# Edge stage of a graph network: gathered rows added by VectorE in place of an identity product on TensorE

**Profiler page.** One profiled execution on the slowest core, in us unless ns is written; L12 is line 12 of the kernel. 1 busy time (PEld: TensorE's weight loads), 2 busy tenths in 40 slices (PEclk: granted clock), 3 DMA queues, 4 the chain that ended last, 5 costly groups with the idle time before them and its releaser, 6 DMA issues. The chain is left out here.

```text
span 3811.5 us, 91343 instructions
## 1 busy us (share of the span) xinstructions
PE 3352.7 (88%) x23502; PEld 2442.5 (64%) x23503; DVE 1470.4 (39%) x4278; ACT 1267.9 (33%) x4012; POOL 853.5 (22%) x928
## 2 busy tenths in 40 slices
PE   4789999999988899896899999999968877788887
PEld 3466767777754444343699999998845555555555
DVE  6777877777720400002543111112332333333333
ACT  5567777878820400001432221113311111111111
POOL 2000000000020000000000000002267777777775
PEclk8999999999999999998799999999978889898998
DMA  3012223333389097985143222224323333333332
GB/s 66 0 50 67 73 79 100 101 101 115 103 211 249 16 231 182 228 199 140 34 133 108 82 77 75 75 75 111 83 70 78 78 80 79 76 78 78 80 79 67
DMA packets 120074, 382.02 MB, mean 100 GB/s; under 512 B 33166, under 2 KB 74620, under 8 KB 106026
## 3 DMA queue, kind: packets, MB, share of 16 engines
q1 hardware_dynamic: 90958, 324.81, 31.5%
q0 software_dynamic: 25664, 51.90, 6.1%
q10 hardware_dynamic: 3154, 1.60, 0.2%
HBM read 294.59 MB, written 83.62 MB: 99 GB/s over the span
## 5 line engine op out<-in xcount | busy, mean ns | idle before, releaser
L2291 POOL DMA_INDIRECT edge_rows<-src_table,src_idx x784 | 758.8, 968 | 240.0 <-issue 238.8
L709 ACT ACTIVATE build_scaled<-build_lanes,w (+1 forms) x1132 | 420.9, 401 | 225.3 <-DVE build_lanes L664 168.0
L781 PE MATMUL build_ps<-build_keys,build_scaled 128*128 (+1 forms) x2264 | 488.6, 297 | 1.0 <-ACT build_scaled L709 0.4
L1133 PE MATMUL prop_ps<-prop_rows,y 125*128 125x500 f32 (+1 forms) x1050 | 408.7, 546 | 50.2 <-DMA prop_rows<-adj_rows 43.3
L664 DVE TENSOR_SCALAR build_lanes<-key_id,lane,one_w 128x128 f16 (+1 forms) x1132 | 388.3, 343 | 134.4 <-PE build_ps L781 61.3
L773 PE MATMUL build_ps<-build_keys,build_lanes 128*128 (+1 forms) x1132 | 341.1, 301 | 93.4 <-issue 43.3
L2435 ACT ACTIVATE edge_act<-edge_ps 128x512 f32<-128x512 f32 x196 | 117.1, 597 | 888.3 <-PE edge_ps L2393 888.3
L666 DVE TENSOR_SCALAR build_keys<-key_id,key,win_base 128x300 f16 (+2 forms) x1132 | 406.0, 359 | 0.8 <-issue 0.5
L2393 PE MATMUL edge_ps<-edge_rows,ident 128*128 128x512 f32 x392 | 265.2, 764 | 116.6 <-DMA edge_rows<-src_table,src_idx 116.0
L2407 PEld LDWEIGHTS edge_ps<-edge_hot,edge_act 128*128 128x128 f32 x1760 | 267.1, 227 | 155.7 <-issue 155.4
L1133 PEld LDWEIGHTS prop_ps<-prop_rows,y 125*128 125x128 f32 x1050 | 188.2, 191 | 269.5 <-issue 196.0
(11 more groups left out here) (368 smaller groups left out, 4728.0 us busy)
## 6 DMA issues: line engine op xcount, KB each, us to landing
prop_rows<-adj_rows SPq DMA_DIRECT2D x85, 1367.2 KB
cnt_panels<-build_cnt SPq DMA_DIRECT2D x50, 683.6 KB
adj_rows<-build_adj_t SPq DMA_DIRECT2D x25, 1367.2 KB
n<-cnt_panels SPq DMA_DIRECT2D x40, 683.6 KB
orders_panel<-cnt_panels SPq DMA_DIRECT2D x40, 683.6 KB
edge_dst_row<-dst_rows SPq DMA_DIRECT2D x196, 125.0 KB
h<-cnt_panels SPq DMA_DIRECT2D x20, 683.6 KB
prop_rows<-adj_rows SPq DMA_DIRECT2D x85, 158.7 KB
```

The lines of the kernel that those rows point to most:

```text
L709: a.activation(places.wide(places.scaled[s], r), places.narrow(places.lanes[s], r, 1), ACT.Copy, scale=g.w12[:, bass.ds(t, 1)]).then_inc(s ...
L781: last = pe.matmul(ps[:, weight_bank(j), 0:KW[j % 2]], places.narrow(places.scaled[s], r, i), moving, start=False, stop=False, skip_group_ ...
L1133: last = pe.matmul(ps[:, c, 0:n * B], (y[0:B] if h else g.h)[:, row, 0:D], rows[row % R][:, b0 * B:(b0 + n) * B], start=at == 0, stop=at = ...
L2291: pool.indirect_dma_start(rows[s][:, i, :], None, dr.table, bass.IndirectOffsetOnAxis(ap=g.src_idx[:, t:t + 1], axis=0)).then_inc(s_rows[s ...
```

**Timings so far.**

| | us |
|---|---|
| median of three runs | 3821.32 |
| profiled execution, its own time | 3813.31 |
| its span | 3811.5 |
| edge stage in it, first gather to the last sum added | 2782 to 3791 |
| from 3300 to 3500: PE, DVE, ACT, POOL busy | 159.8, 63.8, 23.3, 152.4 of 200 |
| granted clock of TensorE from 2800 to 3800, by stretches | 0.82 to 0.91 |

**Reference program.**

```python
m_in = jnp.concatenate([h[src], h[dst], edge_attr], axis=1)
msg = jax.nn.relu(m_in @ msg_w1 + msg_b1) @ msg_w2 + msg_b2
agg = jax.ops.segment_sum(msg, dst, num_segments=h.shape[0])
```

**Modification.** VectorE adds the gathered rows to PSUM's sums and writes `act[s]`; the identity product is gone, and ScalarE's ReLU works on `act[s]` in place. `hot_t` has a buffer for each slot (before: two, used in turn), `hot` and the bank of the sums have one (before: two). `hot_t` is made with `scalar_tensor_tensor` against a broadcast tensor in place of `tensor_scalar` against a value per partition, three groups ahead in place of two. The bounds of the block loops are stored as two numbers instead of one packed number. `s_pre[s]`, on which the gathers wait, is now raised by VectorE's add.

```diff
-                    v.tensor_scalar(hot_t[:, bass.ds(side(n), 1), :].rearrange("p a k -> p (a k)"), dst_row[s][:], g.block_base[0:B, bass.ds(d, 1)], lane[0:B, :],
-                                    ALU.add, ALU.is_equal).then_inc(s_hot_t, 1)
+                    v.scalar_tensor_tensor(hot_t[s][:], dst_row[s][:], g.block_base[0:B, bass.ds(d, 1)],
+                                           lane[0:B, :].to_broadcast([B, W]), ALU.add,
+                                           ALU.is_equal).then_inc(s_hot_t[s], 1)
...
             def sums(r, s):
                 def one(d):
-                    n = added.next()
-
-                    v.wait_ge(s_sum, n)
-                    v.scalar_tensor_tensor(hot[:, bass.ds(side(n), 1), :].rearrange("p a (t k) -> p (a t) k", k=B), bc(g.dst[:, bass.ds(r * (SLOTS * GT) + s * GT, GT)], B),
+
+                    add_sums(added.next())
+                    v.scalar_tensor_tensor(hot[:].rearrange("p (t k) -> p t k", k=B),
+                                           bc(g.dst[:, bass.ds(r * (SLOTS * GT) + s * GT, GT)], B),
...
-                    add_sums(n)
                     v.reg_mov(before, d)
...
+            def with_rows(r, s):
+
+                v.wait_ge(s_part[s], r + 1)
+                v.wait_ge(s_rows[s], r * (16 * GT) + 16 * GT)
+                v.tensor_tensor(act[s][:], ps[:, s, :], rows[s][:].rearrange("p a k -> p (a k)"),
+                                ALU.add).then_inc(s_pre[s], 1)
...
                 for s in range(SLOTS):
-                    if s + 2 < SLOTS:
-                        turned(r, s + 2, False)
-                    elif not last:
-                        turned(r + 1, s + 2 - SLOTS, True)
                     sums(r, s)
+                    ahead(s, 3, turned, True)
+                    ahead(s, 2, with_rows)
...
-                pe.wait_ge(s_rows[s], r * (16 * GT) + 16 * GT)
-                pe.matmul(ps[:, s, :], g.ident[:], rows[s][:].rearrange("p a k -> p (a k)"), start=False, stop=True,
-                          skip_group_check=True).then_inc(s_pre[s], 1)
+                for i in range(1, GT - 1):
+                    edge_values(s, i, start=False, stop=False)
+                edge_values(s, GT - 1, start=False, stop=True).then_inc(s_part[s], 1)
...
-                    a.activation(act[s][:].rearrange("p a k -> p (a k)"), ps[:, s, :], ACT.Relu).then_inc(s_act[s], 1)
+                    a.activation(act[s][:], act[s][:], ACT.Relu).then_inc(s_act[s], 1)
```

More of the change, by code:

```diff
@@ L395, in run @@
         do(pool.tensor_scalar(ends[:], ends[:], ROUND, ROUND, ALU.add, ALU.subtract))
-        do(pool.tensor_scalar(ends[:, 0, :], ends[:, 0, :], float(RANGE), 1.0, ALU.mult, ALU.add))
-        do(pool.tensor_tensor(ends[:, 0, :], ends[:, 0, :], ends[:, 1, :], ALU.add))
-        do(pool.tensor_copy(g.groups[:], ends[:, 0, :]))
+        do(pool.tensor_scalar(ends[:, 1, :], ends[:, 1, :], 1.0, None, ALU.add))
+        do(pool.tensor_copy(g.groups[:], ends[:]))
     return run
@@ L908, in program @@
         g.block_base = sb("block_base", [128, NB])
-        g.groups = sb("groups", [1, NT // 4], I32)
+        g.groups = sb("groups", [1, 2, NT // 4], I32)
         g.spans = sb("spans", [1, 260], I32)
@@ L2212, in __init__ @@
         self.eng, self.g = eng, g
[L2213 to L2217, removed]
+        self.now, self.nxt = ([[eng.alloc_register(name=f"group_{turn}{k}{i}") for i in range(SLOTS)] for k in range(2)]
+                              for turn in ("now", "next"))
+        for k in range(2):
+            eng.load(self.now[k], g.groups[0:1, k, 0:SLOTS])
+            eng.load(self.nxt[k], g.groups[0:1, k, SLOTS:2 * SLOTS])
     def advance(self, r):
-        for c, n in zip(self.cur, self.nxt):
-            self.eng.reg_mov(c, n)
-        self.eng.load(self.nxt, self.g.groups[0:1, bass.ds(r * SLOTS + 2 * SLOTS, SLOTS)])
+        for k in range(2):
+            for now, nxt in zip(self.now[k], self.nxt[k]):
+                self.eng.reg_mov(now, nxt)
+            self.eng.load(self.nxt[k], self.g.groups[0:1, k, bass.ds(r * SLOTS + 2 * SLOTS, SLOTS)])
     def each(self, s, ahead, body):
[L2225 to L2229, removed]
+        of = self.nxt if ahead else self.now
+        lo = self.eng.snap(of[0][s], min_val=0, max_val=NB - 1)
+        end = self.eng.snap(of[1][s], min_val=1, max_val=NB)
         with self.eng.Fori(lo, end) as d:
@@ L2242, in edge_phase @@
         rows = [ph.sb(f"rows{s}", [128, GT, D]) for s in range(SLOTS)]
-        act = [ph.sb(f"act{s}", [128, GT, D]) for s in range(SLOTS)]
-        hot = ph.sb("hot", [128, 2, GT * B])
-        hot_t = ph.sb("hot_t", [B, 2, W], BF16)
+        act = [ph.sb(f"act{s}", [128, W]) for s in range(SLOTS)]
+        hot = ph.sb("hot", [128, GT * B])
+        hot_t = [ph.sb(f"hot_t{s}", [B, W], BF16) for s in range(SLOTS)]
         dst_row = [ph.sb(f"dst_row{s}", [B, W], I16) for s in range(SLOTS)]
@@ L2254, in edge_phase @@
         s_ea = [ph.sem(f"ea{s}") for s in range(SLOTS)]
-        s_hot_t = ph.sem("hot_t")
-        s_free = ph.sem("free")
+        s_hot_t = [ph.sem(f"hot_t{s}") for s in range(SLOTS)]
+        s_free = [ph.sem(f"free{s}") for s in range(SLOTS)]
+        s_part = [ph.sem(f"part{s}") for s in range(SLOTS)]
         s_pre = [ph.sem(f"pre{s}") for s in range(SLOTS)]
@@ L2260, in edge_phase @@
         s_sum = ph.sem("sum")
-        s_added = ph.sem("added")
         s_tick = ph.sem("tick")
@@ L2297, in _ @@
             blocks = Blocks(v, g)
-            made = Counter(v)
+            made = [Counter(v) for s in range(SLOTS)]
             added = Counter(v)
@@ L2301, in _ @@
             v.reg_mov(before, 0)
-            def side(n):
-                return v.snap(n & 1, min_val=0, max_val=1)
             def add_sums(n):
-                v.wait_ge(s_sum, n + 1)
-                v.wait_ge(s_added, n)
+                v.wait_ge(s_sum, n)
                 at = a3.agg_t[:, bass.ds(v.snap(before, min_val=0, max_val=NB - 1) * B, B)]
-                v.tensor_tensor(at, at, ps[:, bass.ds(side(n + 1) + SUMS, 1), 0:B].rearrange("p a k -> p (a k)"),
-                                ALU.add).then_inc(s_added, 1)
+                v.tensor_tensor(at, at, ps[:, SUMS, 0:B], ALU.add)
             def turned(r, s, ahead):
@@ L2318, in one @@
                 def one(d):
-                    n = made.next()
-                    v.wait_ge(s_free, n)
-                    v.tensor_scalar(hot_t[:, bass.ds(side(n), 1), :].rearrange("p a k -> p (a k)"), dst_row[s][:], g.block_base[0:B, bass.ds(d, 1)], lane[0:B, :],
-                                    ALU.add, ALU.is_equal).then_inc(s_hot_t, 1)
+                    v.wait_ge(s_free[s], made[s].next())
+                    v.scalar_tensor_tensor(hot_t[s][:], dst_row[s][:], g.block_base[0:B, bass.ds(d, 1)],
+                                           lane[0:B, :].to_broadcast([B, W]), ALU.add,
+                                           ALU.is_equal).then_inc(s_hot_t[s], 1)
                 blocks.each(s, ahead, one)
@@ L2335, in one, with ahead @@
                                            ALU.add, ALU.is_equal).then_inc(s_hot, 1)
-                    add_sums(n)
                     v.reg_mov(before, d)
                 blocks.each(s, False, one)
-            def round_of(r, last):
+            def with_rows(r, s):
[3 more added lines that the diff above has]
+                                ALU.add).then_inc(s_pre[s], 1)
+            def round_of(r, last):
+                def ahead(s, n, op, *more):
+                    if s + n < SLOTS:
+                        op(r, s + n, *(False for _ in more))
+                    elif not last:
+                        op(r + 1, s + n - SLOTS, *(True for _ in more))
                 for s in range(SLOTS):
-                    if s + 2 < SLOTS:
-                        turned(r, s + 2, False)
-                    elif not last:
-                        turned(r + 1, s + 2 - SLOTS, True)
                     sums(r, s)
+                    ahead(s, 3, turned, True)
+                    ahead(s, 2, with_rows)
             v.memset(ps[:, SUMS, 0:B], 0.0)
[L2350 to L2353, removed]
+            v.memset(a3.agg_t[:], 0.0).then_inc(s_lane, 1)
+            v.wait_ge(s_lane, 3)
+            for s in range(3):
+                turned(0, s, False)
+            with_rows(0, 0)
+            with_rows(0, 1)
             with v.Fori(0, ROUNDS - 1) as r:
@@ L2362, in _, with edge_values @@
             blocks = Blocks(pe, g)
-            used = Counter(pe)
+            used = [Counter(pe) for s in range(SLOTS)]
             summed = Counter(pe)
-            pe.sem_inc(s_sum, 2)
-            pe.sem_inc(s_free, 2)
+            pe.sem_inc(s_sum, 1)
             for s in range(SLOTS):
+                pe.sem_inc(s_free[s], 1)
                 pe.sem_inc(s_pre[s], 1)
-                pe.sem_inc(s_act[s], 1)
+            def edge_values(s, i, **at):
```

(31 more changed lines are left out.)

**Effect.** New time over old: 1.0086, so slower.

The changed kernel is slower, by 0.9%: little, but clear of the noise. Its median is 3848.61 us (3842.51 to 3866.15, 10 runs) against 3818.45 us of the kernel before (3807.16 to 3829.51, 10 runs); the ratio is 1.0086, 95% interval 1.0067 to 1.0105. Its profiled execution took 3842.61 us, with a span of 3840.8 us; that of the kernel before had a span of 3811.5 us.

A forecast was written before the change was run, and what follows sets the result against it. GpSimd's back-to-back gathers were taken to bound the edge stage. To the kernel before were added 18 us for 220 more two-tensor comparisons and 0 to 15 us for the adds: 3842 us, range 3812 to 3900.

The forecast's parts named there:

- GpSimd sets the pace, and taking the identity product from TensorE is worth nothing: Edge stage: gathers and issue gaps fill 911 of 910 us; removing the product, about 1.5 us per group, gains nothing by itself.
- The turned comparison in its two-tensor form costs 18 us, as much as the other does: Edge stage, VectorE: 220 more two-tensor comparisons of about 0.74 us lengthen gathers by an estimated 18 us again.
- the 20 ns that the prediction wrote: Edge stage: mean gather of 968 ns holds some 20 ns over an undisturbed 0.95 us, about 18 us over 784 gathers.
- The new adds cost 0 to 15 us, if they block: Edge stage, VectorE: 196 new adds of about 0.68 us may hold gathers too, costing 0 to 15 us.
- The comparison that was there goes on costing 18 us: Edge stage: the existing 220 two-tensor comparisons account for the 18 us of longer gathers; no change in this was forecast.
- The one-tensor turned comparison does not hold GpSimd back: Edge stage: the one-tensor comparison at 3441.85 overlapped a gather start, and that gather took an undisturbed 0.95 us.
- TensorE's clock may sink, and that is a risk: TensorE: its granted clock, 0.82 to 0.91, may sink with less work; no size in time given.
- The other side: the 18 us vanish because VectorE's operations miss the gather starts: Edge stage: VectorE follows the rows' landing at a fixed phase, 18 us vanish, time 3803 us; chance of faster 0.13.

**Why the prediction was right, and which of its terms were not.**

The main cause: the edge stage lasts as long as GpSimd needs to issue 784 gathers one behind the other, and a VectorE operation that reads two tensors from SBUF holds a gather that starts beside it. The change gave the turned comparison (the one that makes `hot_t`) this form, 220 more such operations, and moved the 220 comparisons that make `hot`, which had it already. The gathers went from 758.8 to 788.9 us, 30.1 us more, and the median time from 3818.45 to 3848.61 us, 30.2 us more. The proof is a run of the changed kernel in which both comparisons read one of their two tensors from PSUM: same operations, same lengths to 1%, gathers down to 740.7 us, and the kernel took 3803.0 us.

By the Trainium skill, page GPSIMD Engine Reference, section Key points, GpSimd shares its SBUF interfaces with VectorE, with contention against instructions that have two SBUF inputs or run in a 2-port perf mode. The traces agree on two SBUF inputs: of the gathers that started 0.15 us or more into the comparison that makes `hot`, with at least 0.13 us of it left and no other VectorE operation beside it, 108 of 108 were held in the changed kernel and 0 of 85 with the operand in PSUM.

The prediction forecast 3842 us, and 3848.61 us were measured. It had the mechanism right; the term that it took over from the kernel before as fixed was mis-sized, so it came this near in part by luck. Point by point:

- *GpSimd sets the pace, and taking the identity product from TensorE is worth nothing.* Right, as far as these runs can tell. GpSimd waited for no other engine in the steady part of the stage, before or after. With no two-tensor comparison on SBUF in either, the kernel with the product took 3799.0 us and the one without it 3803.0.
- *The turned comparison in its two-tensor form costs 18 us, as much as the other does.* Right in size here. Put back to one tensor in the changed kernel, it gave back 18.7 us (3848.6 to 3829.9); put alone into the kernel before, it cost 17 us (3821.0 to 3838.3). The way to it, so much for each 220 comparisons, is not sound: 220 comparisons of this form held gathers for 16.2 us in the kernel before and for 16.0 (turned) and 30.5 us (the other) in the changed one, so that the sizes met is partly luck. The 18 us themselves are 784 times 23 ns over 945; the 20 ns that the prediction wrote would give 16.
- *The new adds cost 0 to 15 us, if they block.* They do not block. Of 118 gathers that ran into an add, which reads PSUM and SBUF, none was held, though the add runs 0.69 us. This term is nought.
- *The comparison that was there goes on costing 18 us.* This was taken for granted and is wrong: in the changed kernel it held 115 gathers for 30.5 us, against 66 for 16.2 us before, nearly half of the loss. With the turned comparison put back it held 96 for 26.5 us, and that is the 9 us by which that kernel stayed above the one before (3829.9 against 3821.0). The forecast of 3842 us had no such term and was 6.6 us short; the some 3 us left in it for the adds (3842 less 3821 and 18), which cost nothing, made up for a part. The comparison starts at other moments now that VectorE waits for the rows; why these fall together with gather starts more often was not tested.
- *The one-tensor turned comparison does not hold GpSimd back.* The step was read from one pair of rows and is wrong as put. The gather shown there started only 0.09 us into it, and gathers that start so early run undisturbed beside the two-tensor form too. In the kernel before, 15 of the 19 gathers that started 0.15 us or more into it, with at least 0.13 us of it left, were held, but it lasts 0.41 us and not 0.74, so little of it is left to wait for: 1.1 us in all. The sum was hardly touched by that. That this form too holds gathers goes with what the Trainium skill says of 2-port perf modes on the page named above, but no run here isolated the mode.
- *TensorE's clock may sink, and that is a risk.* It sank and cost nothing that these runs show. The granted clock from 2800 to 3760 us went from 0.89 to 0.64, and the eight products of a sum took 2.07 us in stretches at the lower level (granted clock 0.50, 1.2 GHz) and 1.16 us at the higher (1.00, 2.4 GHz). The fastest form of the changed kernel ran at 0.67 and took 3803.0 us; the kernel before with one operand in PSUM ran at 0.90 and took 3799.0.
- *The other side: the 18 us vanish because VectorE's operations miss the gather starts.* They met them more often. The 18 us do vanish when no comparison reads two tensors from SBUF; that the changed kernel then took 3803.0 us is another way to the same time.

**What to carry to other kernels.**

Where GpSimd issues gathers back to back and sets the pace, look at the spread of their lengths before counting what TensorE or VectorE could save: here 22 us that could be had (3821.0 to 3799.0) stood in a mean of 968 ns against an undisturbed 945, and the whole loss in its rise to 1006. A VectorE operation costs such a stage by where its operands lie and when it starts, and one operand in PSUM made it free here at the same length. Read a hold from many pairs, sorted by how far into the operation the gather started, and not from one.

**What the hardware showed that was not expected.**

The hold has a sharp form. In the changed kernel, of the gathers that started up to 0.09 us into a two-tensor comparison, 35 of 36 ran undisturbed; the 17 that started 0.10 to 0.15 us into one were all held. A held gather waited until 0.11 to 0.14 us before the comparison's end, at most about 0.5 us. It works both ways, a little: a comparison that had a gather start 0.07 to 0.09 us into it, undisturbed, was the longer one (up to 0.80 us instead of 0.73, turned up to 0.81 instead of 0.75), and with the operand in PSUM none of the 220 of either kind was. So an operation of 0.74 us costs up to 0.5 us or nothing, by its place between two gather starts 1.25 us apart.

The granted clock fell from 0.89 to 0.64 while TensorE's busy time went from 772.7 to 717.7 us of 960; why it fell was not tested. The first of these rows is the kernel before and the second the changed one (window, its length, busy us by engine, granted clock, DMA share, GB/s).

```profile
2800.00:3760.00 960.00, 772.67 (x5350) 531.59 (x5351) 304.00 (x633) 112.29 (x188) 730.09 (x754) 0.89 0.31 78
```

```profile
2800.00:3760.00 960.00, 717.72 (x4816) 578.04 (x4814) 443.74 (x798) 115.24 (x183) 736.47 (x734) 0.64 0.29 76
```

The identity products, 242.6 us in the window of 910 us, are gone; what is left runs slower, the sums' products at a mean of 384 ns where they had 314. With the holds gone, the slower clock cost at most the 4 us between 3803.0 and 3799.0, which the runs cannot tell from nothing.
